# A perceiver layer on one core: the second half of the values computed ahead of the flag's sum, and four constant products in TensorE's order

### What is the reference?

```python
x = x + _L0_xattn_ref(_layernorm(x), ctx_1024, ...)   # 16 heads of 16, sparsemax over 256 context rows
x = x + _L0_attn_ref(_layernorm(x), ...)              # windows of 7, latent k and v, softmax
x = x + _L0_ffn_ref(_layernorm(x), ...)               # 8 experts, top 2, gelu, 256 -> 1024 -> 256

# in the cross attention
kh = _split_heads(k @ Wk + bk)
vh = _split_heads(v @ Wv + bv)
scores = jnp.einsum('bhqd,bhkd->bhqk', qh, kh) * scale
attn = sparsemax(scores)          # clip(scores - tau, 0), tau so that the weights sum to 1
out = jnp.einsum('bhqk,bhkd->bhqd', attn, vh)
```

### What was edited?

TensorE's list of steps changes, and nothing of what the other engines do. `F:v1+` carries a lag of one pass: in pass p it computes the second half of the values of tile p - 1, between turn2 and the flag, no longer right after v0 at the end of pass p - 1. `B:warm_turn2` at the head of a pass (from the third on) runs three products of the identity with wk, 128x512 each, into bank 3; `F:warm_scores3` ahead of the logits runs one of the same size, also into bank 3. What they write is overwritten by the flag's sum and by the scores that follow, and no engine reads it. The tail has v1 of the last tile behind its first turn2. (`warm_flag` is in the table and not in the list.)

```diff
--- before.py
+++ after.py
@@ -69,9 +69,9 @@
 
 ORDER = {
     "PE": """
-        C:turn2 B:flag C:attend2 B:again0 F:stats B:tau B:weights0 F:norm B:again1 B:weights1 F:queries B:attend
-        C:proj B:out F:keys B:norm2 C:router B:qkv F:scores0 F:scores1 B:latent B:windows F:scores2 C:logits F:scores3
-        F:v0 F:v1""",
+        B:warm_turn2 C:turn2 F:v1+ B:flag C:attend2 B:again0 F:stats B:tau B:weights0 F:norm B:again1 B:weights1 F:queries B:attend
+        C:proj B:out F:keys B:norm2 C:router B:qkv F:scores0 F:scores1 B:latent B:windows F:scores2 F:warm_scores3 C:logits F:scores3
+        F:v0""",
     "ACT": """
         C:turn2 F:stats C:attend2 M:sums00 M:sums01 B:weights0 M:sums02 F:norm M:sums10 B:weights1 M:sums11 M:sums12
         B:attend M:sums20 M:sums21 M:sums22 B:norm2 F:keys M:sums30 C:router B:qkv F:scores0 B:latent F:scores1
@@ -89,7 +89,7 @@
 
 DRAIN = {
     "PE": """
-        C:turn2:5 C:attend2:5 B:flag:6 B:again0:6 B:tau:6 B:weights0:6 R:rank:0 B:again1:6 B:weights1:6 C:proj:5
+        C:turn2:5 F:v1:7 C:attend2:5 B:flag:6 B:again0:6 B:tau:6 B:weights0:6 R:rank:0 B:again1:6 B:weights1:6 C:proj:5
         B:attend:6 B:out:6 C:router:5 B:norm2:6 B:qkv:6 E:turn:0 C:logits:5 B:latent:6 E:turn:1 E:up0:0 E:up1:0
         B:windows:6 E:up2:0 E:up3:0 B:flag:7 E:down0:0 E:down1:0 E:down2:0 E:turn:2 B:again0:7 B:tau:7 E:down3:0
         B:weights0:7 E:up0:1 E:up1:1 C:turn2:6 E:up2:1 B:again1:7 E:up3:1 B:weights1:7 E:down0:1 C:attend2:6
@@ -138,9 +138,14 @@
 }
 
 
+def lag(stage, step):
+
+    return LAG[stage] + step.count("+")
+
+
 def plan(engine):
 
-    whole = [(stage, step, p - LAG[stage]) for p in range(T) for stage, step in ORDER[engine] if p >= LAG[stage]]
+    whole = [(stage, step.strip("+"), p - lag(stage, step)) for p in range(T) for stage, step in ORDER[engine] if p >= lag(stage, step)]
     return whole + [(stage, step, int(t)) for stage, step, t in (x.split(":") for x in DRAIN[engine].split())]
 
 
@@ -155,6 +160,8 @@
 
     return WHERE[name, t][1] + 1
 
+
+WARM = {"warm_scores3": ("s7", 1), "warm_turn2": ("fl", 3), "warm_flag": ("fl", 0)}
 
 STARTS = 4
 LEVELS = [5] + [8] * (EVALS - 2) + [5]
@@ -993,7 +1000,16 @@
                 pool.wait_ge(*due("xn3", t))
                 pool.tensor_copy(x3_all[:, t, 0:D], xn3[:, :]).then_inc(sem("x3_kept"), 1)
 
+        def pe_warm(pe, step, t):
+
+            name, times_over = WARM[step]
+            wait_free(pe, name, t)
+            for _ in range(times_over):
+                mm(ps(name)[:, :], ident[:, :], flat(wk[:, :, :]), start=True, stop=True)
+
         def pe_step(pe, stage, step, t):
+            if step in WARM:
+                return pe_warm(pe, step, t)
             if stage == "F":
                 pe_front(pe, step, t, *divmod(t, 2))
             if stage in "BC":
```

### What does the profiler show before the change?

One profiled execution on the slowest core, in us unless ns is written; L12 is line 12 of the kernel. 1 busy time (PEld: TensorE's weight loads), 2 busy tenths in 40 slices (PEclk: granted clock), 3 DMA queues, 4 the chain that ended last, 5 costly groups with the idle time before them and its releaser, 6 DMA issues.

```text
span 609.7 us, 13789 instructions
## 1 busy us (share of the span) xinstructions
PE 483.8 (79%) x4664; PEld 394.5 (65%) x4664; DVE 383.1 (63%) x1517; ACT 345.3 (57%) x1097; POOL 178.0 (29%) x285
## 2 busy tenths in 40 slices
PE   3654697697789779779778976869899997999992
PEld 2423466575566556657556654758788986999992
DVE  4569879779958958967995997975146331112210
ACT  1359587889678868777967886755314310111110
POOL 4221523303602422330260242533023531222221
PEclk9966789779769769877975976669999997999997
DMA  9100170100100010079700000230569441692223
GB/s 294 39 6 1 57 273 2 45 2 10 44 2 10 5 42 10 1 209 305 185 1 3 11 1 2 74 98 2 149 220 356 118 121 36 175 303 44 35 37 87
DMA packets 38248, 52.03 MB, mean 85 GB/s; under 512 B 3952, under 2 KB 31856, under 8 KB 38160
## 3 DMA queue, kind: packets, MB, share of 16 engines
q1 hardware_dynamic: 20592, 22.43, 12.5%
q10 hardware_dynamic: 12800, 19.60, 9.6%
q0 software_dynamic: 4784, 9.12, 6.3%
HBM read 35.40 MB, written 16.79 MB: 86 GB/s over the span
## 4 chain that ended last, share of the span: by engine, by line
PE 43%; DVE 25%; ACT 15%; POOL 8%; issue 6%; DMA 1%; POOLq 0%; DVEq 0%; ACTq 0%; SPq 0%
ACT junk L703 11%; PE bank L1208 7%; PE bank L1218 7%; DVE junk L840 6%; PE bank L496 4%; PE bank L526 4%; PE bank L1360 4%; PE bank L1371 3%; DVE st_scores L825 2%; POOL guess L951 2%; POOL e L982 2%; PE bank L595 2%; PE bank L511 2%; DVE aT L765 2%; PE bank L545 2%
## 5 line engine op out<-in xcount | busy, mean ns | idle before, releaser
L703 ACT ACTIVATE junk<-scores,u_it 128x256 bf16<-128x256 f32 x415 | 204.7, 500 | 23.1 <-POOL u_it L955 10.5
L840 DVE SCALAR_TENSOR_TENSOR junk<-scores,u_it,blank 128x256 bf16<-128x256 f32 x225 | 96.5, 479 | 0.0
L703 ACT ACTIVATION_READ_ACCUMULATOR junk<-scores,u_it 128x1 f32 x415 | 80.1, 193 | 0.0
L1224 ACT ACTIVATE scores<-bank 128x512 f32<-128x512 f32 x24 | 14.3, 597 | 80.1 <-PE bank L1208 80.1
L463 PE MATMUL bank<-wv,ctxT 128*128 128x256 f32 x128 | 44.9, 527 | 8.4 <-ACT scores L638 8.4
L825 DVE BATCH_NORM_STATS2 st_scores<-scores 128x6 f32<-128x256 f32 x128 | 43.2, 407 | 8.0 <-ACT scores L638 8.0
L463 PEld LDWEIGHTS bank<-wv,ctxT 128*128 128x128 f32 x128 | 34.5, 276 | 20.7 <-ACT scores L638 12.7
L395 POOL TENSOR_SCALAR ve<-mv 128x1 f32<-128x1 f32 x24 | 5.4, 226 | 143.6 <-DVE mv L389 143.4
L412 PE MATMUL bank<-ident,xn 128*128 128x128 f32 x74 | 17.2, 330 | 31.8 <-DVE xn L401 28.7
L1260 POOL DMA_INDIRECT sums<-xn,token x12 | 18.6, 1552 | 76.5 <-DVE xn L1253 76.5
L526 PE MATMUL bank<-aT,vz 128*32 128x64 f32 x1024 | 36.1, 223 | 4.9 <-issue 2.6
(11 more groups left out here) (190 smaller groups left out, 1075.0 us busy)
## 6 DMA issues: line engine op xcount, KB each, us to landing
lists<-blank SPq DMA_DIRECT2D x1, 9540.0 KB, 37.7
ctxT<-in_ctxT SPq DMA_DIRECT2D x8, 512.0 KB, 3.7
wup<-in_upT ACTq DMA_DIRECT2D x4, 1024.0 KB, 5.1
wdn<-in_downT ACTq DMA_DIRECT2D x4, 1024.0 KB, 8.8
wup<-in_upT POOLq DMA_DIRECT2D x2, 1024.0 KB, 8.1
wdn<-in_downT POOLq DMA_DIRECT2D x2, 1024.0 KB, 11.0
scores<-in_upT ACTq DMA_DIRECT2D x2, 1024.0 KB, 5.5
scores<-in_downT ACTq DMA_DIRECT2D x2, 1024.0 KB, 9.1
```

The lines of the kernel that those rows point to most:

```text
L703: last = act.activation(junk[:, b, j, :], s_sb[i][:, b, j, :], ACT.Relu, bias=u_it[:, it, b, j:j + 1], accum_out=f_it[:, it, b, j:j + 1])
L840: last = dve.scalar_tensor_tensor(out=junk[:, b, j, :], in0=s_sb[i][:, b, j, :], scalar=u_it[:, it, b, j:j + 1], in1=zeros, op0=ALU.add, o ...
```

### How long did it take before?

| | before |
|---|---|
| time, median of 3 (lowest to highest) | 611.96 us (609.38 to 612.0) |
| profiled execution's own time | 611.5 us |
| its span | 609.7 us |
| mean granted TensorE clock | 0.849 |

### What did the forecast say?

The prediction took a pass as a serial chain through all engines, TensorE its main link from the flag on; 7 x 3 = 21 us gained, less 2 to 3 us, gave 593 us, range 583 to 611.

### What happened to the run time?

New time over old: 0.9897, so faster.

The changed kernel takes 604.28 us (median of 7 runs, 602.14 to 608.26), the kernel before 610.42 us in the same comparison (608.76 to 612.38): ratio 0.9897, 95% interval 0.987 to 0.9924. It is faster by 1%, some 6 us, and the interval leaves out 1; 18 to 19 us were forecast.

The account below looks back on a forecast made before the run.

Parts of the forecast that it names:

- The hole ahead of the flag costs the clock, and filling it keeps it: Ahead of the flag: TensorE idles 2.18 us, then gets clock 0.50 for 13.6 us; v1 moved there holds full clock.
- Three constant products ahead of turn2 keep TensorE busy so that v1 runs at full clock: Between v0's end and turn2: three constant products keep TensorE busy; v1 at full clock takes about 1.7 us.
- v1 takes 1.7 us, fits into 2.18 us and delays nothing: Between turn2 and the flag: v1, half of 5.97 us shortened to full clock, about 1.7 us, fits the 2.18 us hole.
- Four and a half microseconds on TensorE, 3 us kept of them in each of seven places: Behind the flag: 0.81 + 4 x 0.92 = 4.5 us; ScalarE takes part back, 3 us kept, six steady passes plus tail.
- The 0.9 us booked for weights0: First weights behind the flag: one of four 0.92 us gains, taken to change about as the scores' 2.09 to 1.17.
- The 1.8 us booked for again1 and weights1: Second score repeat and weights behind the flag: two of the four 0.92 us gains at full clock.
- Nothing is given back ahead of the flag: From far to the flag: v1 fits the 2.18 us hole, so no flag delay was subtracted from the 21 us.
- The slower case: At the flag: clock falls anyway, v1 takes about 3.0 us, flag 0.8 us later, 7 x 0.8 = 5.6 us, 617.5 us; slower 0.09.

### Why the forecast had the cause right and the size three times too large

The main cause of the measured 1% is TensorE's granted clock just behind the flag's sum. Before, in four of the six steady passes (those with the flags of tiles 0 to 5), TensorE idled 2.18 us ahead of the flag, and the clock stood at 0.50 for the next 13.6 us; after, it is 1.00 through attend2, again0, tau and weights0, which run in 1.15, 1.17, 0.33 and 1.15 us instead of 1.96, 2.09, 0.47 and 2.09. weights0 starts 3.9 us behind the flag instead of 6.07 (4.2 in the second pass, whose attend2 was at full clock before as well; the first pass, without an attend2, gained nothing there). That it is the clock and not the moved work is shown by the kernel before with two products of constants in the same place: 605.43 us, ratio 0.9915, against 604.28 us, ratio 0.9897, for the change. Nothing reads what they compute, and attend2 took 1.15 to 1.17 us in every steady pass that has one behind them. The Trainium skill says in "TensorE: Matmul & The Clock Gate", section "Part 1: The HAM clock gate", that a gate lets TensorE's clock through at 1.2 or 2.4 GHz by how busy the engine has been recently. The traces agree in the main: 0.50 was granted behind the 2.18 us of idle time, and 1.00 through weights0 where the change filled them; exceptions are named below.

Point by point, as the prediction put it:

- **The hole ahead of the flag costs the clock, and filling it keeps it: right.** With the four constant products alone and v1 at its old place, attend2 took 1.73 us in a pass that still had 2.19 us idle ahead of the flag and 1.15 us in one that had none. In another pass with 2.18 us idle the clock fell one step later: attend2 took 1.15 us, again0 1.38 and weights0 2.09.
- **Three constant products ahead of turn2 keep TensorE busy so that v1 runs at full clock: true of four passes, and not what made the gain.** In these the constants ran partly at the lower level (3.23 to 4.00 us) and reached up to the next product, and v1 took 1.89 us; in the other two they were over early (2.74 us), TensorE idled 3.13 us, and v1 took 2.55 and 3.11 us. With v1 moved alone, turn2 and v1 ran at the lower level (3.59 and 2.85 us), and the clock was back to 1.00 as the flag ended. That kernel took 605.29 us, ratio 0.9909, the same as the whole change within the intervals.
- **v1 takes 1.7 us, fits into 2.18 us and delays nothing: mis-sized.** It took 1.89 us at full clock and up to 3.11 us in passes in which TensorE had idled 2.1 to 3.1 us ahead of turn2. The estimate scaled half of v0 and v1's 5.97 us as if all of it had run at the lower level; it was a mix, as eight of these products take 3.78 us at the lower level and 1.89 at the upper. The flag started 0.06 to 1.11 us behind far in the five middle passes, 1.34 us in the first and 3.40 us in the tail, where turn2 and v1 were both at the lower level (3.60 and 3.03 us).
- **Four and a half microseconds on TensorE, 3 us kept of them in each of seven places: the step that failed.** From the flag to attend the six passes won 0.18, 1.17, 3.50, 2.84, 2.46 and 1.88 us, 12.0 us together and 2.0 on average, and the flag in the tail brought 0.35 us more. Seven equal places was too many: the first pass has no attend2 and ran again0 at full clock before as well, and so did the second pass with attend2. The 0.9 us booked for weights0 are worth nothing: from weights0 to again1 it is 3.71 us at either clock, since again1 waits for VectorE to write xn (the normalised rows of the next tile) and then aT (the attention weights). VectorE does these behind the threshold's copy, in its own order, after statistics that go through VectorE and GpSimd. The 1.8 us booked for again1 and weights1 came in full in one pass only; in the other five the clock fell during or right after these waits, and weights1 took 1.92 to 2.01 us instead of 1.07. The changed kernel with one more constant product, 1.13 us, in that hole held the clock in every steady pass. It brought flag to attend to 11.9 us (11.1 in the first pass) and the flag of tile 6 another 5.07 us forward, and took 597.01 us, ratio 0.9782; 4.4 us of the distance between the two profiled runs arose at a stop in the tail that this one lacked.
- **Nothing is given back ahead of the flag: wrong.** Of the 12.0 us, 5.2 us had arrived at the flag of tile 6 (370.90 to 365.73 us). The other 6.9 us went ahead of the flags, 6.2 of them between far and the flag: summed over seven flags, the flag starts 7.6 us after far is written instead of 1.4 us. After the change TensorE itself is what ends last there; in one pass the chain runs v0 3.78, constants 3.60, turn2 1.75, v1 1.73 us and then the flag. From attend to far it is 35.6 to 35.9 us in the five passes in a row, 35.6 us before the change, so v1's move freed no one there.
- **The slower case, a clock that falls all the same and a flag 0.8 us late each time (5.6 us in all): half of it came.** The clock did not fall at once: attend2, again0 and weights0 were at full clock in all steady passes. But the flag was late, by 6.2 us more than before over seven flags, 0.9 us each, as much as that case had named; the forecast itself had put this term at nothing.

What stays open: whether v1 in front of the flag costs anything on balance. The kernel before with two constant products ahead of the flag and one behind weights0 had the flag right behind far (0.06 us) in all steady passes but took 601.79 us, with the clock lost in one pass and two stops of 2.77 and 2.66 us inside attend. Without the first of these its flag of tile 6 would have come at some 358.5 us (an estimate: 361.22 - 2.77), against 360.66 us in the changed kernel with its one more constant product; that would speak for a cost of v1. The runs don't separate the three.

### What carries over to other kernels?

Before booking a faster clock, go through the stretch link by link: a product whose successor waits for another engine gives back all it wins, and the wait it leaves behind can cost the next links their clock. Fill the hole that comes right ahead of the links on the chain, and ask which engine ends last there once it is filled: filler at the lower level takes nearly twice as long (2.08 us instead of 1.13 for one product here) and may become the chain. Test with useless work first; here two constants did as well as moving real work, and one more in the next hole gained more than the change.

### What did the runs show of the hardware that was not expected?

- The clock came back from 0.50 to 1.00 through work at the lower level that had no pause. With v1 moved and no constants there were 4.5 us of turn2 and v1 at a mean of 0.53, busy throughout, and then 12 us at 1.00, although TensorE was busy for only 7.5 us of them.
- A fall isn't settled by the nearest hole alone. With two constants ahead of the flag and only 0.46 us idle before it, again0 and weights0 took 1.17 and 1.15 us in most passes and 2.09 us each in one.
- Inside attend, 128 small products in a row, TensorE stopped for 2.0 to 3.2 us with no releaser in six of the seven kernels, and the stop goes with the place in the program. In the attend of the last tile it stood behind 112 of the 128 products in the kernel before and with v1 moved alone, behind 60 in the changed kernel and with the constants alone, behind 88 with two constants in the place of v1, and behind 76 with those two and one behind weights0. That is earlier by exactly the 0, 52, 24 and 36 product instructions that TensorE's program has more than the kernel before (4664, 4716, 4688 and 4700 in the profiles). The last two of these kernels have a second stop, in the attend of tile 4, and it moved likewise: from behind 125 products to behind 115, with 20 and 30 product instructions added ahead of it. By this count the fastest kernel (4728) would have stopped behind 48 and did not. What TensorE stops for is not shown. The stop also costs clock: in the changed kernel the 68 products behind it ran at a granted clock of 0.56. It is as large as half of the change's gain, so kernels a few microseconds apart have to be compared with their stops read off each trace.
